# x1 turned by VectorE and moved by GpSimd's DMAs, with the casts of x in eight pieces

**Trace summary.** One profiled execution on the slowest core, in us unless ns is written; L12 is line 12 of the kernel. 1 busy time (PEld: TensorE's weight loads), 2 busy tenths in 40 slices (PEclk: granted clock), 3 DMA queues, 4 the chain that ended last, 5 costly groups with the idle time before them and its releaser, 6 DMA issues.

```text
span 1570.4 us, 24377 instructions; the slowest of 8 cores (1545.2 to 1570.4 us)
## 1 busy us (share of the span) xinstructions
PE 1507.2 (96%) x7724; PEld 734.1 (47%) x7832; DVE 793.3 (51%) x1427; ACT 521.3 (33%) x1108; POOL 410.0 (26%) x695
## 2 busy tenths in 40 slices
PE   6999999899989998999999999999999999999996
PEld 2555455344534453444544444544444454444454
DVE  2436365564547355662554761554780453667055
ACT  3522713440435023620244500344500244530034
POOL 0351011070006410272100652100654000176400
PEclk9999999999999999999999999999999999999999
DMA  9999998848973879458595396674497344549701
GB/s 272 318 232 147 117 213 140 195 97 276 107 215 84 253 146 214 135 139 292 94 229 153 90 280 225 88 234 144 104 267 215 135 150 146 148 123 278 204 1 55
DMA packets 87400, 272.89 MB, mean 174 GB/s; under 512 B 13024, under 2 KB 18416, under 8 KB 76912
## 3 DMA queue, kind: packets, MB, share of 16 engines
q1 hardware_dynamic: 59072, 186.86, 38.2%
q0 software_dynamic: 28208, 84.46, 30.3%
HBM read 249.25 MB, written 51.38 MB: 191 GB/s over the span
## 4 chain that ended last, share of the span: by engine, by line
PE 80%; DMA 10%; POOL 3%; DVE 3%; issue 2%; DVEq 1%; SPq 1%; ACT 0%; POOLq 0%; ACTq 0%
PE ps L814 25%; PE ps L863 16%; PE ps L945 7%; PE ps L956 7%; PE ps L798 7%; PE ps L912 7%; DMA x_ring<-xtb 6%; POOL p_sb L569 3%; DMA p_sb<-p_sb 3%; PE ps L852 2%; PE ps L841 2%; PE ps L788 2%; PE ps L939 2%; PE ps L1018 1%; DMA x_ring<-wkt 1%
## 5 line engine op out<-in xcount | busy, mean ns | idle before, releaser
L814 PE MATMUL ps<-x_ring,zt 128*128 128x512 bf16 (+3 forms) x2198 | 456.8, 367 | 20.9 <-DMA x_ring<-xtb 17.0
L863 PE MATMUL ps<-p_sb,x_ring 128*128 128x512 bf16 x1728 | 374.3, 379 | 3.2 <-DMA p_sb<-p_sb 3.2
L814 PEld LDWEIGHTS ps<-x_ring,zt 128*128 128x128 bf16 x2240 | 214.8, 99 | 255.8 <-issue 30.5
L1312 DVE TENSOR_REDUCE nm<-ps 128x1 f32<-128x512 f32 (+2 forms) x288 | 186.1, 646 | 259.0 <-PE ps L814 252.4
L1154 ACT ACTIVATE p_sb<-ps,nm 128x512 bf16<-128x512 f32 (+2 forms) x288 | 187.3, 652 | 260.6 <-DVE nm L1312 260.3
L569 POOL DMA_DIRECT2D p_sb<-p_sb x432 | 234.8, 552 | 119.5 <-DVE p_sb L1337 55.1
L863 PEld LDWEIGHTS ps<-p_sb,x_ring 128*128 128x128 bf16 x1728 | 168.7, 98 | 206.2 <-issue 4.1
L569 POOL DMA_DIRECT2D zt<-p_sb x96 | 52.6, 557 | 557.6 <-DVE p_sb L1337 556.7
L1140 ACT ACTIVATE ot<-ps 128x512 bf16<-128x512 f32 x32 | 19.1, 597 | 455.5 <-PE ps L863 433.5
L549 POOL TENSOR_TENSOR rstd<-vpe,mhalf 128x1 f32<-128x1 f32 x64 | 54.5, 891 | 408.2 <-DVE vpe L1361 408.1
L1220 ACT ACTIVATE ot<-ps,b_sb 128x512 bf16<-128x512 f32 x224 | 146.2, 697 | 37.4 <-PE ps L945 34.9
(11 more groups left out here) (108 smaller groups left out, 1096.1 us busy)
## 6 DMA issues: line engine op xcount, KB each, us to landing
x_ring<-xtb SPq DMA_DIRECT2D x66, 1024.0 KB, 12.3
x_ring<-xnb SPq DMA_DIRECT2D x66, 1024.0 KB, 7.4
p_sb<-p_sb POOLq DMA_DIRECT2D x432, 64.0 KB, 4.7
xnb<-xn POOLq DMA_DIRECT2D x8, 2048.0 KB, 43.4
x<-xo SPq DMA_DIRECT2D x28, 512.0 KB, 11.4
xtb<-xt POOLq DMA_DIRECT2D x12, 1024.0 KB, 21.8
out<-x POOLq DMA_DIRECT2D x24, 512.0 KB, 7.5
zt<-p_sb POOLq DMA_DIRECT2D x96, 64.0 KB, 1.9
```

Source lines behind the costliest of these rows:

```text
L814: mm = t.matmul(ps[b][:, 0:w], zt[:, ec * 512 + j * 128:ec * 512 + (j + 1) * 128], xs[:, off + ec * 512:off + ec * 512 + w], start=(ec == ...
L863: mm = t.matmul(ps[b][:, :], ring[:, off + k * 1024:off + k * 1024 + 128], turned_keys(g, c // 2, c % 2 * 4 + k), start=False, stop=(last ...
L1312: v.tensor_reduce(nm[:, k:k + 1], src[:, 0:width(g, c, j)], AX.X, ALU.max, negate=True).then_inc(s_nm, 1)
```

**Starting point.**

- median of 3 runs (lowest, highest): 1571.89 us (1565.82, 1738.54)
- profiled execution, its own time: 1571.96 us
- its span, slowest core (core 6): 1570.4 us
- spans of the eight cores: 1545.2 to 1570.4 us
- busy PE / DVE / ACT / POOL: 96% / 51% / 33% / 26%
- chain that ended last: PE, DMA, POOL, DVE: 80%, 10%, 3%, 3%
- q1 (SyncE's loads) / q0 (GpSimd's queue), share of 16 DMA engines: 38.2% / 30.3%
- casts: xtb<-xt (12 of 1024 KB) / xnb<-xn (8 of 2048 KB), issue to landing: 21.8 / 43.4 us
- moves p_sb<-p_sb (432 of 64 KB), issue to landing: 4.7 us
- core 6, group 4: projection ends / scores begin / third score chunk begins: 989 / 1005 / 1012 us
- clocks granted to the eight cores, mean: 0.991 to 0.997

**Reference program.**

```python
q, k, v = x @ Wq, x @ Wk, x @ Wv
scores = where(causal_mask, -inf, q @ k.T)
attn = softmax(scores * 1024 ** -0.5)
x = layernorm(x + (attn @ v) @ Wo)                 # "x1"
H = gelu((x @ U1) @ V1 + b1)                       # rank 256, d_ff 4096
x = layernorm(x + (H @ U2) @ V2 + b2)
```

**Modification.**

- In groups 0 to 6 the layer norm writes x1 into `x16` in blocks, VectorE turns each row block in place (32 x 32 squares), and GpSimd issues 16 DMAs that move the quarters to `x1t`; `narrow` reads `x1t` in blocks of 32. TensorE's transposes and the copies out of PSUM stay for group 7 only.
- The exponentials of the next group that overwrite `x16` wait for those DMAs.
- The casts of an iteration are eight DMAs of half a chunk (four in iteration 0): the first goes at once, the second after z tile 4, the others after the first score tile of one key chunk each.
- The moves of a pair use four semaphores, by a xor b, and each set of four waits only for the same set of the pair before.

```diff
             wo(g, range(4))
-            z(g + 1, range(7))
-            turned_rows(g, range(4))
-            z(g + 1, [7])
+            z(g + 1, range(8))
             scores(g + 1, range(chunks(g + 1)))
...
-            def cast_xt(c):
-                g.dma_start(out=xtb.ap()[c], in_=xt_d.ap()[c]).then_inc(d_ct[c], 16)
-
-            def cast_xn(gg):
-                g.dma_start(out=xnb.ap()[2 * gg:2 * gg + 2].rearrange("c k m -> (c k) m"),
-                            in_=xn_d.ap()[2 * gg:2 * gg + 2].rearrange("c k m -> (c k) m")
-                            ).then_inc(d_cn[gg], 16)
+            def cast_xt(c, h):
+                g.dma_start(out=xtb.ap()[c][h * 64:(h + 1) * 64, :], in_=xt_d.ap()[c][h * 64:(h + 1) * 64, :]
+                            ).then_inc(d_ct[c], 16)
+
+            def cast_xn(c, h):
+                g.dma_start(out=xnb.ap()[c][h * 256:(h + 1) * 256, :],
+                            in_=xn_d.ap()[c][h * 256:(h + 1) * 256, :]).then_inc(d_cn[c // 2], 16)
+
+            def casts(gi):
+
+                pieces = [(cast_xt, 2 * gi + 4 + p // 2, p % 2) for p in range(4)] if gi > 0 else []
+                pieces += [(cast_xn, 2 * gi + 4 + p // 2, p % 2) for p in range(4)]
+                for p, (fn, c, h) in enumerate(pieces):
+                    if p == 1:
+                        g.wait_ge(s_full, RING[("z", gi + 1, 4)] + 1)
+                    if p > 1:
+                        g.wait_ge(s_full, RING[("s", gi + 1, p - 2, row_order(p - 2)[0])] + 1)
+                    fn(c, h)
...
                     rstd_of(j, s_mv1, s_rs1, 4 * gi + j + 1)
+
+            def move_normed(gi):
+                g.wait_ge(s_xturned, 4 * gi + 4)
+                for a in range(4):
+                    for b in range(4):
+                        g.dma_start(out=bass.AP(x1t, 32 * b * 4096 + a * 256, [[4096, 32], [1024, 4], [1, 256]]),
+                                    in_=quarter_from(0, a, b)).then_inc(d_x1t, 16)
...
                     g.wait_ge(s_clear, 6)
-                if before > 0:
-                    g.wait_ge(d_turn, 256 * before)
-                for a in range(4):
-                    for b in range(4):
+                for k in range(4):
+                    if before > 0:
+                        g.wait_ge(d_turn[k], 64 * before)
+                    for a in range(4):
+                        b = a ^ k
                         g.dma_start(out=quarter_to(gg, i, a, b), in_=quarter_from(i, a, b)
-                                    ).then_inc(d_turn, 16)
+                                    ).then_inc(d_turn[k], 16)
...
                                 "(f p) r -> p f r", p=128)).then_inc(d_u2, 16)
-            cast_xt(4)
-            cast_xt(5)
-            cast_xn(0)
-            cast_xn(1)
+            for c in (4, 5):
+                for h in range(2):
+                    cast_xt(c, h)
+            for c in range(4):
+                for h in range(2):
+                    cast_xn(c, h)
...
                 norm1(gi)
+                if gi < LAST:
+                    move_normed(gi)
                 if gi + 2 < NG:
-                    if gi > 0:
-                        cast_xt(2 * gi + 4)
-                        cast_xt(2 * gi + 5)
-                    cast_xn(gi + 2)
+                    casts(gi)
                 if gi < LAST and wide(gi + 1):
...
                 n, off = claim(("s", g, t))
-                s.wait_ge(d_ct[c], 16)
+                s.wait_ge(d_ct[c], 16 if c < 4 else 32)
                 s.dma_start(out=ring[:, off:off + 4096], in_=xtb.ap()[c]
...
                     for i in range(2):
-                        s.wait_ge(d_cn[i], 16)
-                s.wait_ge(d_cn[g], 16)
+                        s.wait_ge(d_cn[i], 64)
+                s.wait_ge(d_cn[g], 64)
                 for c in value_chunks(g):
...
                 for n, i in enumerate(pairs(g)):
-                    t.wait_ge(d_turn, 256 * (pair_number(g, n) + 1))
+                    for k in range(4):
+                        t.wait_ge(d_turn[k], 64 * (pair_number(g, n) + 1))
                     if i == g:
...
                     t.wait_ge(d_u1, 16 * 8)
-                for j in part_rows(g, hf):
-                    for h in range(2):
-                        emptied(("xt", g, j, h))
+                if g < LAST:
+                    t.wait_ge(d_x1t, 256 * (g + 1))
+                else:
+                    for j in part_rows(g, hf):
+                        for h in range(2):
+                            emptied(("xt", g, j, h))
                 for rc in range(2):
...
                     for k in range(8):
+                        if g < LAST:
+                            src = bass.AP(x1t, k * 32, [[4096, 128], [256, 16], [1, 32]])
+                        else:
+                            src = x1t[:, k * 512 + q0:k * 512 + q0 + w]
                         mm = t.matmul(ps[b][:, 0:w], u1_sb[:, k * 256 + rc * 128:k * 256 + (rc + 1) * 128],
-                                      x1t[:, k * 512 + q0:k * 512 + q0 + w], start=(k == 0), stop=(k == 7))
+                                      src, start=(k == 0), stop=(k == 7))
                     mm.then_inc(s_full, 1)
...
                         t.wait_ge(d_ml, 16)
-                    for f in range(7):
+                    for f in range(8):
                         z_tile(g + 1, f)
-                    turn_normed(g)
-                    z_tile(g + 1, 7)
                     for ti in range(chunks(g + 1)):
...
                     sc.wait_ge(s_nm, n)
+                    if g > 0 and c == 0 and i == 0:
+                        sc.wait_ge(d_x1t, 256 * g)
                     k = j * 16 + ti
...
                 if g < LAST:
-                    for f in range(7):
+                    for f in range(8):
                         z_out(g + 1, f)
-                    normed_out(g)
-                    z_out(g + 1, 7)
                     if g + 1 == 4:
...
                 v.wait_ge(s_rs1, 4 * g + j + 1)
-                norm(x16[:, j * 1024:(j + 1) * 1024], g, j, j).then_inc(s_x16, 1)
+                if g == LAST:
+                    norm(x16[:, j * 1024:(j + 1) * 1024], g, j, j).then_inc(s_x16, 1)
+                    return
+                sub = lambda t: t.rearrange("p (k b w) -> p k b w", b=4, w=32)
+                v.tensor_scalar(bass.AP(P, j * 1024, [[32768, 128], [32, 8], [256, 4], [1, 32]]), sub(row(g, j)),
+                                mv[:, 2 * j:2 * j + 1], rstd[:, j:j + 1], ALU.subtract, ALU.mult)
+
+            def turn_normed(g, j):
+
+                v.transpose(x16[:, j * 1024:(j + 1) * 1024], x16[:, j * 1024:(j + 1) * 1024]
+                            ).then_inc(s_xturned, 1)
...
                 if g < LAST:
-                    normed_out(g)
+                    v.drain()
+                    for j in range(4):
+                        turn_normed(g, j)
                     nt = chunks(g + 1)
```

More of the change, by code:

```diff
@@ L90, in xp_by, with xt_by @@
     return "xp_act" if h == 0 and j < 3 else "xp_dve"
[L93 to L96, removed]
+def xt_by(j):
+    return "xt_act" if j < 2 else "xt_dve"
 def psum_numbers():
@@ L148, in turned_rows @@
             for h in range(2):
-                put(ring, ring_out, ("xt", g, j, h), xt_by(g, j, h))
+                put(ring, ring_out, ("xt", g, j, h), xt_by(j))
     def wo(g, js):
@@ L368, in build_program @@
         s_x16, s_u2 = S("x16"), S("u2")
-        s_turned, d_turn, s_clear = S("turned"), S("d_turn"), S("clear")
+        s_xturned, d_x1t = S("xturned"), S("d_x1t")
+        s_turned, s_clear = S("turned"), S("clear")
+        d_turn = [S(f"d_turn{k}") for k in range(4)]
         s_mv1, s_rs1, s_mv2, s_rs2, s_ln2 = S("mv1"), S("rs1"), S("mv2"), S("rs2"), S("ln2")
@@ L918, in turn_normed @@
                 for j in js:
-                    t.wait_ge(s_x16, 4 * g + j + 1)
+                    t.wait_ge(s_x16, j + 1)
                     for h in range(2):
@@ L1194, in normed_out @@
                     for h in range(2):
-                        if xt_by(g, j, h) == "xt_act":
+                        if xt_by(j) == "xt_act":
                             tile_full(sc, ("xt", g, j, h))
@@ L1409, in normed_out @@
                     for h in range(2):
-                        if xt_by(g, j, h) == "xt_dve":
+                        if xt_by(j) == "xt_dve":
                             tile_full(v, ("xt", g, j, h))
```

**Predicted.** The prediction took TensorE, busy 96% of the span, to bound the kernel. It summed 1571.9 - 13.5 (transposes) - 17 (paced casts) - 2 (p_sb waits) + 2 (x1 moves) = 1541 us, range 1527 to 1560.

**Effect.** Slower: a run takes 4.8% more time than it did.

The changed kernel is slower: over the executions fit to compare, its time divided by that of the kernel before is 1.0482, 95% interval 1.042 to 1.0545. Its median is 1645.62 us (1642.28 to 1711.29, 4 runs); the median of before had by then moved to 1655.22 us because some executions of any program here are disturbed, so the ratio is to be read and not the medians. The profiled execution took 1643.85 us, its slowest core spans 1642.3 us, the others 1593.7 to 1637.5.

A forecast was written before the change was run, and what follows sets the result against it.

The forecast's parts named there:

- The transposes are 13.5 us of TensorE: Groups 0 to 6: removing TensorE's transposes of x1, 1.93 us of waits on the chain per group, saves 13.5 us.
- The projection from blocks of 32 costs nothing: Projection: its rhs now comes in blocks of 32 elements, as in line 863's sums; nothing charged.
- Pieces paced by the score tiles give 17 us back: x_ring waits, groups 2 to 4: eight paced casts leave loads room; two thirds of 17.0 + 8.3 back, 17 us.
- The clock's 8.3 us: Groups 2 to 4: granted clock of 0.92, 0.94 and 0.97 over 42, 55 and 52 us costs 8.3 us more.
- The moves fit in 18 us, charged 2 us: x1 path: VectorE's turns 4.6 us, sixteen issues 8.8, landing 4.7, together 18 us before the overwriting exp; 2 us charged.
- The landing of 4.7 us: x1 moves: time to land after issue, taken from the table, 4.7 us within the 18 us.
- The forecast's way to the slower side: Moves queue behind loads, landing 15 us late every group; seven stalls, 49 us, casts' waits kept: 1607 us; slower 0.04.
- Waits for p_sb moves fall from 3.2 to about 1 us: p_sb moves: four semaphores let a quarter move once its own source quarter is free; waits 3.2 us to about 1.

**Why the prediction was wrong.**

The forecast was 1541 us, a gain; the change lost 4.8%. The main cause is one wait. The sixteen x1 moves of group 0 stood in GpSimd's DMA queue behind twelve casts issued 40 us ahead of them, and none of their packets started before 191.5 us, though they were issued from 140.1 us on: they took 54 to 64 us to land, ScalarE's exp waited 59.3 us for them and TensorE 51.6 us. Issuing those casts behind the moves, with all else as changed, brought the ratio from 1.0482 to 1.0121, that is 3.6% or 57 us. The Trainium skill, page "DMA: Bandwidth & Descriptors", section "SWDGE vs HWDGE vs iDMA", says that only one software queue is allocated and that its ring is drained packet by packet; by that rule later moves queue behind earlier casts, and the trace agrees, with 56.3 us in the median for group 0 and 2.0 us for the other groups.

The second cause is that the casts start later. With the moves ahead of them they leave 20 us after the projection's end instead of 5 (iteration 2), and run on through the score chunks; the four loads on the chain then take 40 us each. TensorE waited 46.4 us for the loads in place of 17.0, and the clock at half around these waits made its matmuls slower. A hold on the casts in the kernel before, and nothing else, raised these waits to 57.0 us and the time by 2.9%.

Point by point:

- *The transposes are 13.5 us of TensorE.* Right: 32 of 256 remain, and their busy time fell from 16.9 to 2.3 us. With the casts of both kernels placed alike but for the start, TensorE was busy 1497.1 us with the new turning and 1507.1 with its own, 10.0 less.
- *The projection from blocks of 32 costs nothing.* Right in the cost: 29.1 us for 144 matmuls, against 29.0 us for the 142 recorded before. They are the first product of the low-rank block, though, and not the projection.
- *Pieces paced by the score tiles give 17 us back.* This step failed. As the only change to the kernel before they did: ratio 0.9891, or 17 us, and the waits for loads down to 1.1 us at most. But the prediction read the pacing without asking when the issuing engine reaches it. Behind the turns and sixteen moves of 0.55 us each, three of the thresholds were already past, so four pieces left at once, 20 us late. With the moves of group 0 ahead of the casts, TensorE waited 38.4 us for loads when the late casts were whole and 39.0 when they were pieces: the pace was worth nothing there.
- *The clock's 8.3 us are to be had besides the waits.* Right in kind and counted twice in part, as the stretches it was taken over hold the waits too. With the paced casts as the only change the 2240 score matmuls took 452.3 us, at least 4.5 less than before (456.8 us for the 2198 recorded). In the changed kernel it went the other way: they took 469.0 us. Behind the longest stall, 51.6 us, the clock cost only about 2 us of work, since it was at half mostly while nothing ran.
- *The moves fit in 18 us, charged 2 us.* This is the step that decided the sign. The landing of 4.7 us was a median over moves of later groups, the first of them issued at 323 us, none behind the casts of the start. It held for x1's moves in groups 1 to 6 (1.9 to 7.5 us) and missed group 0 by 50 us. In iteration 2 norms, turns and issues took 20 us from the projection's end and the landing 2, some 22 in all. The forecast's way to the slower side put 15 us into every group and blamed the loads; what came was 54 to 64 us in one group, behind GpSimd's own casts.
- *Waits for p_sb moves fall from 3.2 to about 1 us.* 1.6 us on the slowest core. The four semaphores were not run alone, so what they gave is not shown.

With both causes taken away (the casts of the start behind group 0's moves, and the pieces of the keys issued when a group's sums end) the kernel ran at 0.9885 of before, and so did, at 0.9892, the kernel with the same early casts, TensorE's own turning and one semaphore for the p_sb moves. So the gain is the one that the placing of the casts gives without the new turning. The 10.0 us of TensorE's busy time that the new turning saves did not show in the time: 9.1 us went to a wait for group 1's moves behind casts and stores in the queue and 4.0 us to one for VectorE in group 1's projection, whose cause was not looked into. Whether an order exists in which it remains was not tried.

**What to carry to other kernels.**

Before a small, urgent transfer is put on a queue, list what the same engine has issued and not yet landed, group by group, the first group above all: a median landing time says nothing of the one that finds a full queue. And ask what the new instructions push back on their own engine: here nine microseconds of issues, behind a chain that ends later, moved the bulk casts from a stretch where no loads were wanted into one where they were. Thresholds pace transfers only if the engine gets to them before they are passed.

**What the runs showed of the hardware.**

A small transfer waits for what its own queue was given before it, while another queue is served on the same DMA engines. GpSimd's moves of group 0, issued from 140.1 us on, had no packet started before 191.5 us, behind 179 packets of casts; SyncE's loads, issued from 151.9 us on, had their first packet at 158.5.

Beside bulk casts the loads of another queue get a small share of the bytes. These are packets counted in the traces of the slowest cores in iteration 2, from the time at which both queues have packets to the start of the last cast packet (packets; KB of one; GB/s; mean us of one), q0 being GpSimd's casts and q1 SyncE's loads:

```
before, 416.9 to 435.9 us              q0   64  32 KB  110 GB/s  4.40 us | q1   80  8 KB   34 GB/s  0.56 us
before, casts late, 403.9 to 442.2 us  q0  128  32 KB  110 GB/s  4.40 us | q1  145  8 KB   31 GB/s  0.59 us
after, 453.7 to 493.6 us               q0  128  32 KB  105 GB/s  4.45 us | q1  209  8 KB   43 GB/s  0.54 us
before, paced, 403.0 to 433.7 us       q0   80  32 KB   85 GB/s  4.41 us | q1  376  8 KB  100 GB/s  0.47 us
```

With whole casts little more than one load packet passes for each cast packet, 8 KB against 32 KB, so that loads get 34 GB/s in the kernel before; a load of 1024 KB takes 31 us at that rate, and the one on the chain there took 31.0. The Trainium skill, page "DMA: Bandwidth & Descriptors", section "Queues, rings and completion order", says that each DMA engine takes turns between its queues packet by packet; the 80 packets against 64, and 145 against 128, are near to it. Casts in halves of a chunk let more through, 209 against 128 when they start late and 376 against 80 when they are paced. The paced pieces leave up to 7 us apart and are 16 packets each, one for each DMA engine if they are spread evenly; a packet takes 4.4 us, so the cast queue would stand empty in between. That is an estimate from these figures, and what orders the packets was not isolated.
